# Two gathered columns of a graph layer, picked by TensorE one step earlier

**Trace summary.** How to read it: one execution, slowest core, us unless ns; L and a number is a source line. 1 busy time by engine, 2 the same in 40 slices (tenths; PEclk the granted TensorE clock), 3 DMA queues, 4 the chain that set the end, 5 groups by cost and what they waited for, 6 DMA issues and landing times. The chain is left out here.

```text
span 4235.6 us, 46406 instructions
## 1 busy us (share of the span) xinstructions
PE 2843.2 (67%) x14588; PEld 2155.5 (51%) x14588; DVE 3413.7 (81%) x7244; ACT 2018.3 (48%) x2719; POOL 3053.6 (72%) x3176
## 2 busy tenths in 40 slices
PE   4878846666666666666666666667666666666679
PEld 3666634444444454445544444445444445444458
DVE  6878789966998669986799767997689966898666
ACT  4323356533665236653366424663356632665236
POOL 5776677777777777777777777777777777777740
PEclk9988867777777777777777777767777777777779
DMA  6554566666666666666666666666666666666641
GB/s 221 162 177 151 168 192 212 215 219 221 198 214 212 222 215 205 214 226 223 203 213 205 227 220 199 213 206 223 224 210 214 215 219 209 215 221 194 188 154 49
DMA packets 411355, 856.34 MB, mean 202 GB/s; under 512 B 66851, under 2 KB 247974, under 8 KB 394726
## 3 DMA queue, kind: packets, MB, share of 16 engines
q0 software_dynamic: 152160, 415.70, 31.7%
q1 hardware_dynamic: 258950, 437.67, 30.6%
HBM read 710.50 MB, written 142.61 MB: 201 GB/s over the span
## 5 line engine op out<-in xcount | busy, mean ns | idle before, releaser
L498 POOL DMA_INDIRECT gb<-h_table,idx x3166 | 3048.7, 963 | 1033.6 <-issue 954.6
L1285 PE MATMUL ps_av<-hz,lk 128*128 128x256 f32 x3584 | 1070.1, 464 | 85.9 <-DVE hz L985 85.8
L892 DVE TENSOR_REDUCE hl<-gb 128x256 f32<-128x3328 f32 x127 | 734.8, 5786 | 342.6 <-DMA gb<-h_table,idx 304.0
L1285 PEld LDWEIGHTS ps_av<-hz,lk 128*128 128x128 f32 x3584 | 843.3, 242 | 306.2 <-issue 154.9
L892 DVE TENSOR_REDUCE gb<-gb 128x256 f32<-128x3328 f32 x128 | 748.4, 5847 | 4.8 <-DMA gb<-h_table,idx 4.8
L1354 PE MATMUL ps_l<-w,hcat 128*128 128x256 f32 x1016 | 455.2, 626 | 85.7 <-ACT hcat L654 85.7
L1350 PE MATMUL ps_l<-cf,hl 128*128 128x128 f32 x508 | 112.0, 361 | 573.6 <-issue 493.1
L654 ACT COPY hcat<-ps_l 128x512 f32<-128x512 f32 x127 | 74.5, 586 | 741.6 <-PE ps_l L1350 741.6
L515 ACT ACTIVATE sg<-ps_c 128x1024 bf16<-128x1024 bf16 x256 | 260.2, 1017 | 331.5 <-PE ps_c L1235 320.9
L1354 PEld LDWEIGHTS ps_l<-w,hcat 128*128 128x128 f32 x1016 | 309.5, 319 | 193.2 <-ACT hcat L654 128.5
L1350 PEld LDWEIGHTS ps_l<-cf,hl 128*128 128x128 f32 x508 | 73.0, 180 | 618.6 <-issue 618.6
(11 more groups left out here) (181 smaller groups left out, 4002.2 us busy)
## 6 DMA issues: line engine op xcount, KB each, us to landing
ad<-in_adj SPq DMA_DIRECT2D x128, 1024.0 KB
p_rest<-lk SPq DMA_DIRECT2D x112, 512.0 KB, 3.5
lk<-p_rest SPq DMA_DIRECT2D x112, 512.0 KB, 4.2
gb<-h_table,idx POOLq DMA_INDIRECT x3166
edges_t<-stage SPq DMA_DIRECT2D x32, 1024.0 KB
edges<-edges_t SPq DMA_DIRECT2D x64, 512.0 KB, 6.6
xl<-in_x SPq DMA_DIRECT2D x128, 128.0 KB
hl<-h_table SPq DMA_DIRECT2D x128, 128.0 KB
```

The source lines that it names most:

```text
L498: pool.indirect_dma_start(gb[c][:, s + (c > 0), :], None, table[tb], bass.IndirectOffsetOnAxis(idx[u][:, k:k + 1], 0)).then_inc(gathered[c ...
L892: V.tensor_reduce(dst, gb[c][:, :, :].rearrange("p k c -> p c k"), AX.X, ALU.max).then_inc(maxed[c], 1)
L1285: ins = T.matmul(ps_av[:, k * C:(k + 1) * C], lk[jj][:, k * P:(k + 1) * P], hz[jj][:, :], start=False, stop=False)
```

**Timings so far.**

| what | us |
| --- | --- |
| time, median of 3 runs | 4224.18 (4218.36 to 4225.51) |
| the profiled execution | 4237.53, span 4235.6 |
| TensorE (PE) busy | 2843.2 (67%) |
| VectorE (DVE) busy | 3413.7 (81%) |
| ScalarE (ACT) busy | 2018.3 (48%) |
| GpSimd (POOL) busy | 3053.6 (72%) |

**Task.**

```python
def _L0_gnn_ref(A, X, W, b):          # S = 25
    mask = A != 0
    pri = -jnp.arange(N, dtype=jnp.float32)
    scores = jnp.where(mask, pri, neg_inf)
    vals, idx = jax.lax.top_k(scores, S)
    valid = vals > neg_inf
    feats = jax.vmap(lambda x, i: x[i])(X, idx)
    feats = jnp.where(valid[..., None], feats, neg_inf)
    agg = feats.max(axis=2)
    degree = mask.sum(axis=-1)
    agg = jnp.where((degree <= S)[..., None], jnp.maximum(agg, 0.0), agg)
    h = jnp.concatenate([X, agg], axis=-1)
    return jax.nn.relu(jnp.einsum('bnf,fo->bno', h, W) + b)

h = jnp.maximum(_layernorm(x), 0.0)
x = x + _L0_gnn_ref(adj, h, W0, b0)
h = jnp.maximum(_layernorm(x), 0.0)
x = x + _L1_gnn_ref(h, adj, W1, a)    # attention: softmax over axis 1, times h, gelu
```

**Patch.**

- Tile 0 has picks too, so all 16 tiles of the first batch have 23 gathers.
- Step v now does the work for tile v + 2 instead of v + 1: VectorE's one-hots stand at the end of its step, behind the maximum of chunk 0 of tile v + 1; TensorE's spread and both picks stand at the end of its step. The picks of tiles 0 and 1 are done ahead of step 0.
- ScalarE copies the picks of tile v + 1 early in step v, behind the copy of the transposes.
- The keys need one buffer (top2) instead of two.
- SyncE loads the next batch's rows (xn) for the normalisation one step ahead, behind the loads of the next tile, in all batches.

```diff
         def picks(g):
-            return 2 if 1 <= g < TILES else 0
+            return 2 if g < TILES else 0
@@ SyncE, step
-                if n:
-                    m = (b + 1) * PAIRS + t - N_FIRST
-
-                    sp.wait_ge(hn_stored[u], (b + 1) * 64 + (t - N_FIRST) // 2 * 16)
-                    load_xn(m, xn[u][:, :, :], xn_in[u])
...
+                if n_next:
+
+                    sp.wait_ge(hn_stored[1 - u], (b + 1) * 64 + (t + 1 - N_FIRST) // 2 * 16)
+                    load_xn((b + 1) * PAIRS + t + 1 - N_FIRST, xn[1 - u][:, :, :], xn_in[1 - u])
@@ ScalarE, step
                     nc.scalar.copy(hcat[:, :, :], ps_t[:, :].rearrange("p (k n) -> p k n", n=P)).then_inc(S["cat_ready"], 1)
+                if v < LAST and picks(v + 1):
+                    copy_picks(v + 1)
...
-                if v < LAST and picks(v + 1) > 1:
-                    copy_picks(v + 1)
@@ ScalarE, ahead of step 0
+            if picks(0):
+                copy_picks(0)
@@ VectorE, ahead of step 0
+            one_hots(0)
             search(o, 1, 0, True, False)
             read_words(o, 2)
             search(o, 2, 1, True, True)
             chunk_max(o, 0, 0)
+            one_hots(1)
@@ VectorE, step
-                    if v < LAST:
-                        for k in range(picks(v + 1)):
-                            one_hot(v + 1, k)
                     dve.wait_ge(S["out0_done"], v + 1)
...
                 if new and not sweep:
                     item_leaky(o, it, 0)
+                if v + 2 <= LAST:
+                    one_hots(v + 2)
@@ TensorE, step
-                spread(v + 1)
                 if l:
                     pe.wait_ge(l_in[u], (b * PAIRS + i) * 32 + 32)
                     pe.wait_ge(maxed[1], v + 2)
...
                 if a:
-                    transpose_signs(v + 4, 0)
-                if picks(v + 1) > 0:
-                    pick(v + 1, 0)
-                if a:
-                    transpose_signs(v + 4, 1)
+                    transpose_signs(v + 4)
...
-                if picks(v + 1) > 1:
-                    pick(v + 1, 1)
                 if a:
                     make_words(v + 4)
...
+                if v + 2 <= LAST:
+                    spread(v + 2)
                 if old:
                     av(it - 1, 1)
                     if t % 8 == 0:
                         close_sweep()
+                if v + 2 <= LAST:
+                    pick(v + 2)
@@ TensorE, ahead of step 0
             for a in range(4):
-                transpose_signs(a, 0)
-                transpose_signs(a, 1)
+                transpose_signs(a)
+                if a == 2:
+                    spread(0)
                 make_words(a)
-            pe.wait_ge(S["consts_in"], 16 * 3)
+                if a == 2:
+                    pick(0)
+            spread(1)
+            pick(1)
```

More of the change, by code:

```diff
@@ L127, in graph_layers @@
         cand2 = sb("cand2", [P, KEEP, WORD], fp32)
-        top2 = [sb(f"top2_{u}", [P, 32], fp32) for u in range(2)]
+        top2 = sb("top2", [P, 32], fp32)
         place = sb("place", [P, TILES], fp32)
@@ L344, in load_p, with step @@
                 sp.dma_start(lk[jj][:, 0:HALF], p_rest[i % 32 - 16]).then_inc(p_in[jj], 16)
-            def step(b, tb, t, n, a, l, e, w, last, new, old):
+            def step(b, tb, t, n, n_next, a, l, e, w, last, new, old):
                 v = b * TILES + t
@@ L412, in step @@
                         sp.wait_ge(S["cat_transposed"], b * TILES)
-                    store_hn(1 - tb, t - N_FIRST, m, u, xn[u][:, :, :])
+                    store_hn(1 - tb, t - N_FIRST, (b + 1) * PAIRS + t - N_FIRST, u, xn[u][:, :, :])
                 if t % 4 == 3 and l and not (last and t == 15):
@@ L431, in round_ @@
                 for t in range(TILES):
-                    step(b, tb, t, n=0 <= t - N_FIRST < PAIRS and not last, a=not (last and t >= 10),
+                    step(b, tb, t, n=0 <= t - N_FIRST < PAIRS and not last,
+                         n_next=0 <= t + 1 - N_FIRST < PAIRS and not last, a=not (last and t >= 10),
                          l=True, e=(t == 15 and not last) or (not first and t < 7),
@@ L672, in step @@
                     evacuate_signs(v + 4, (v + 4) % 8 * P, 1)
-                if v < LAST and picks(v + 1) == 1:
-                    copy_picks(v + 1)
                 if rest:
@@ L854, in search @@
                     dve.wait_ge(order, nn)
-                    nn = o.mark(V.max(top2[u][:, 0:8], nodes))
+                    nn = o.mark(V.max(top2[:, 0:8], nodes))
                 for r in range(1, 4):
@@ L861, in search @@
                         dve.wait_ge(order, nn)
-                        nn = o.mark(V.match_replace(work, top2[u][:, 8 * r - 8:8 * r], nodes if r == 1 else work, 0.0))
+                        nn = o.mark(V.match_replace(work, top2[:, 8 * r - 8:8 * r], nodes if r == 1 else work, 0.0))
                     if find_words and r < 3:
@@ L870, in search @@
                         dve.wait_ge(order, nn)
-                        nn = o.mark(V.max(top2[u][:, 8 * r:8 * r + 8], work))
+                        nn = o.mark(V.max(top2[:, 8 * r:8 * r + 8], work))
                 if find_words:
@@ L878, in search @@
                     dve.wait_ge(order, nn)
-                    V.tensor_scalar(idx[u][:, :], top2[u][:, 0:KEEP], -1.0, float(N), ALU.mult, ALU.add
+                    V.tensor_scalar(idx[u][:, :], top2[:, 0:KEEP], -1.0, float(N), ALU.mult, ALU.add
                                     ).then_inc(S["idx_ready"], 1)
@@ L892, in chunk_max, with one_hots @@
                 V.tensor_reduce(dst, gb[c][:, :, :].rearrange("p k c -> p c k"), AX.X, ALU.max).then_inc(maxed[c], 1)
[L895 to L902, removed]
+            def one_hots(g):
+                for i in range(picks(g)):
+                    dve.wait_ge(S["keys_spread"], picked_before(g + 1))
+                    dve.wait_ge(S["picked"], picked_before(g))
+                    V.tensor_tensor(onehot[i].rearrange("p (m n) -> p m n", n=P),
+                                    spread_keys[i].unsqueeze(1).to_broadcast([P, TILES, P]),
+                                    place[:, :].unsqueeze(2).to_broadcast([P, TILES, P]), ALU.is_equal
+                                    ).then_inc(S["onehot_ready"], 1)
             o = Order(order)
@@ L1228, in _, with transpose_signs @@
             T = nc.tensor
-            def transpose_signs(a, half):
+            def transpose_signs(a):
                 pe.wait_ge(S["signed"], a + 1)
                 pe.wait_ge(S["words_read"], a)
[L1233 to L1237, removed]
+                for half in range(2):
+                    pe.wait_ge(S["edges_ready"], 2 * a + half)
+                    for m in range(PAIRS):
+                        ins = T.transpose(sgt[:, m * P:(m + 1) * P],
+                                          sg[:, (half * PAIRS + m) * P:(half * PAIRS + m + 1) * P], identb)
+                    ins.then_inc(S["signs_transposed"], 1)
             def spread(g):
@@ L1246, in spread, with pick @@
                         pe.wait_ge(S["leaky_ready"], g // TILES * TILES)
-                    ins = T.matmul(spread_keys[i], top2[g % 2][:, k:k + 1].to_broadcast([P, P]), ident, start=True, stop=True)
+                    ins = T.matmul(spread_keys[i], top2[:, k:k + 1].to_broadcast([P, P]), ident, start=True, stop=True)
                     if i == picks(g) - 1:
                         ins.then_inc(S["keys_spread"], 1)
-            def pick(g, i):
+            def pick(g):
                 b = g // TILES
[L1254 to L1263, removed]
+                for i in range(picks(g)):
+                    pe.wait_ge(S["onehot_ready"], picks_before(g) + i + 1)
+                    if b:
+                        pe.wait_ge(S["rows_in"], 32 * b)
+                    else:
+                        pe.wait_ge(S["hn_ready"], PAIRS)
+                    pe.wait_ge(S["picks_copied"], picked_before(g))
+                    for m in range(TILES):
+                        ins = T.matmul(picked_rows[i], onehot[i][:, m * P:(m + 1) * P], rows_of(b, m), start=m == 0, stop=m == TILES - 1)
+                    if i == picks(g) - 1:
+                        ins.then_inc(S["picked"], 1)
             def make_words(a):
@@ L1429, in _ @@
             pe.wait_ge(S["zeros_ready"], 1)
+            pe.wait_ge(S["consts_in"], 16 * 3)
             for a in range(4):
-                transpose_signs(a, 0)
-                transpose_signs(a, 1)
+                transpose_signs(a)
+                if a == 2:
+                    spread(0)
                 make_words(a)
-            pe.wait_ge(S["consts_in"], 16 * 3)
+                if a == 2:
+                    pick(0)
+            spread(1)
+            pick(1)
             pe.wait_ge(S["weights_in"], 16 * 4)
```

**Predicted.** Gathers bound the later batches, a serial loop of 37 us instead of 30.8 the first. Fourteen loops (87 us), some 20 us ahead of step one, less about 15, gave about +92: 4316 us, range 4270 to 4350.

**After the run.** The edit cost 2.6% of the run time.

The changed kernel takes 4330.0 us (median of 4 runs, 4327.55 to 4338.42) against 4221.27 us for the kernel before on the same chip: a ratio of 1.0261, 95% interval 1.0242 to 1.0280. It is 109 us slower.

A forecast was written before the change was run, and what follows sets the result against it.

The forecast's parts named there:

- That the chain forms, and its links: First batch: picks 16.2 us, transposes to product at most 7.0, x to chunk maximum 13.7, one-hot 2.3 become serial; 37 taken.
- The step from the transposes to x: First batch, each step: transposes, copy and product take at most 7.0 us in the serial loop.
- That nothing passes the picks: First batch: next tile's transposes stand behind the picks, and VectorE's search behind transposes and product; no separate size.
- The fourteen steps: First batch: fourteen loops of 37 us instead of 30.8 cost 87 us.
- Ahead of the first step: TensorE also does the picks of tiles 0 and 1 before the first transposes, some 20 us.
- What is given back: Last steps without picks and the gathers' slack return about 15 us.
- the 92 us of the sum: Whole kernel: fourteen loops and the later start, less what is given back, about +92 us.
- That the early row loads give little: After the first batch gathers set the pace, with 79 us of true waits, so earlier loads give little back.
- The way to the faster side: First batch: picks finish before the chunk is gathered, steps fall to 29 us, 4194 us in all; faster given 7%.
- a faster product: First batch loop: with picks of 7.1 us each and a faster product, about 35 us instead of 39.2.

**Why the prediction was right, and where its terms were off.**

The prediction was a slowdown to 4316 us (4270 to 4350), measured was 4330.0.

**The main cause.** The change puts the two picks of a tile at the end of TensorE's step, behind one-hots that VectorE makes at the end of its own, and ahead of the next tile's transposes in TensorE's program. So picks, transposes, product, search and one-hot became one serial chain, and a step of the first batch went from 30.4 to 37.3 us. With the picks cut to a sixteenth the kernel took 4250.05 us instead of 4330.0; with the picks at full length but behind the product 4280.36 us; with the keys spread ahead of h (the second layer's products) and the one-hots made ahead of the chunk maximum 4276.68 us. Undoing the whole pick part and keeping the early row loads gave 4208.49 us. Of these the picks' length and place are the main part (80 and 50 us less; the two overlap and do not add up). TensorE does no more work in a step than before: it does it where everybody waits. Cutting the picks still leaves 27 us over the kernel before, in which the one-hots' new place on VectorE has a share.

**That the chain forms, and its links.** It was said that picks (16.2 us), transposes to product (at most 7.0), x to the end of the chunk maximum (13.7) and the first one-hot (2.3) become serial, 39.2 us by the rows of before, 37 taken. Measured 37.4 in one step: 15.8, 3.8, 13.6, 2.3, and 1.9 us more that were not in the sum, VectorE's wait for the spread keys. The sum let the one-hot follow the chunk maximum, but the branch through TensorE (the transposes of y, the words of a later tile, h and the spread) was the longer one: in the changed kernel's step the maximum ended at 366.13 us and the one-hot started at 368.01. The step from the transposes to x was forecast too long: 7.0 us, measured 3.8. The 7.0 us ran on to the next pick, some 0.8 us behind the bias, and the rest is the clock, for the picks just ahead leave TensorE at the faster one. So two terms were off, by +3.2 and -1.9 us; that 37 came so near to 37.4 is in part luck, as it was chosen between 39.2 and 35 and not worked out.

The windows (length, busy of the five engines, granted clock, DMA share, GB/s) show the clock. In the kernel before, 370.5 to 379 us hold the product and the first part of the first pick, at the lower level:

```profile
370.50:379.00 8.50, 8.50 (x25) 6.06 (x26) 6.60 (x11) 1.96 (x4) 6.37 (x8) 0.50 0.83 286
```

The same view of the changed kernel: first the words, h and the spread, which come after idle time of TensorE, then the transposes and the product, right behind the picks:

```profile
361.00:368.00 7.00, 5.66 (x47) 4.45 (x47) 5.14 (x1) 2.90 (x8) 0.94 (x1) 0.52 0.00 0
386.00:390.00 4.00, 3.33 (x19) 2.27 (x18) 0.08 (x1) 2.88 (x3) 3.08 (x4) 1.00 0.42 116
```

**That nothing passes the picks.** The step from "the picks stand ahead" to "the transposes wait" rests on engines that execute in the order of the program. In the changed kernel the chunk's maximum was ready at 378.26 us and the transposes started at 385.99 us, right at the end of the picks. VectorE waited 10.7 us at x in each step, though nothing in the search behind x depends on x. By the Trainium skill, page "Perfetto Trace Analysis", section "Tensor Engine Instruction (MATMUL, LD_WEIGHTS)", TensorE reorders only to a limited degree, it can pull weight loads ahead of products under way, and VectorE is strictly first in, first out. The trace agrees: the transposes' weight load started at 385.77 us, ahead of the end of the picks at 386.14, and their products not before 385.99.

**The fourteen steps, mis-sized by 9 us.** Said were 14 x (37 - 30.8) = 87 us, measured 14 x (37.27 - 30.39) = 96 us, as the step before is 30.4 us and not 30.8 (400 us of a window divided by 13 waits in it, which is not a whole number of steps) and the one after a little over 37.

**Ahead of the first step.** Said were some 20 us, measured 18.6 us (71.16 to 89.76). With tile 0 gathered whole the start came 12.8 us earlier and the time fell by 8 us.

**What is given back, mis-sized by 9 us.** Said were about 15 us from the last steps and the gathers' slack. The step without a pick gave 6 us and the next took 2 back; some 2 more came in the rest of the span. Together with the fourteen steps this is the difference between the 92 us of the sum and the 109 us measured.

**That the early row loads give little.** For the later batches, where the gathers set the pace, this was argued from idle time that is nearly all issue. For the first batch it was passed over, and there it was wrong: alone, the loads made the kernel 15 us faster (4208.49 against 4223.44 us), as VectorE's wait for the rows delayed the one-hots and x behind them. On top of the early loads the pick part costs 121.5 us (4330.0 - 4208.5). What the loads give in the changed kernel was not measured.

**The way to the faster side.** The rival, given 7%, was a fall to the gathers' 29 us a step, which needed picks that end ahead of the gathers, out of everyone's way. They did end ahead of them: in the step looked at the picks ended at 386.14 us, and the last gather of the same tile at 395.35. But they were in the way of the transposes, and GpSimd, through with its gathers, waited 113.9 us for a chunk's buffer in thirteen steps where it had waited 25.3 us in eleven.

**What to carry to other kernels.**

To compute something a step earlier does not help if its input is made late and it stands, in an in-order engine, ahead of work that others wait for: write down the loop through all engines (who waits at each link, and what stands ahead in the program) and add it up before and after. Here that sum from the timeline of one step gave 35 to 39 us, and the step took 37.3. Where two branches meet, add up both: here the one through TensorE was 1.9 us longer than the one through VectorE's maximum, and the shorter one had been added up. A wait that vanishes from the profile (62 us here) says nothing until it is seen what stands in its place, and work that stood inside a wait costs its full length when it is moved out of it.

**What had not been expected of the hardware.**

The prediction had allowed for a faster product, without a size. The same eight product instructions took 3.78 us when TensorE had idled ahead of them and 1.99 us right behind the picks, and with the picks cut they went back to 3.78 us (granted clock 0.50 there, 1.00 behind the picks). With the transposes ahead and the bias behind it, that is 6.7 us against 3.9 us from the transposes to x, 2.8 us a step that the picks gave back.

So removing 16 us of TensorE's work shortened the step by only 5.1 us (37.3 to 32.2). From the end of the first one-hot to the transposes it went from 15.7 to 7.9 us, as the second one-hot and the other chunk's maximum, hidden behind the picks until then, came into the chain; and the slower clock took 2.8 us of that back.
